# A feed-forward, attention, feed-forward kernel: narrower waits at its start, a reordered second routing, additions moved into the last expert block, and attention maxima in two parts

**Profiler page.** The page is one execution under the profiler, slowest core; times in us unless marked ns, Lnnn a source line. Parts: engine busy times, 40 slices in busy tenths (PEclk is TensorE's granted clock), DMA queues, the critical chain, the costliest instruction groups (busy, mean ns, idle before and its releaser), DMA issues. The chain is left out here.

```text
span 1440.5 us, 28514 instructions
## 1 busy us (share of the span) xinstructions
PE 1249.8 (87%) x7970; PEld 811.8 (56%) x7971; DVE 955.2 (66%) x3291; ACT 696.0 (48%) x1359; POOL 875.8 (61%) x992
## 2 busy tenths in 40 slices
PE   4999988699998658999999999779999989988872
PEld 2556555577766434554555555345656567766651
DVE  5887875355444468999999998366867543346664
ACT  1111110366555439888888888511111146555551
POOL 1465656444787547787777752136666647777773
PEclk9999989799999979999999999879999999999996
DMA  9993223689999713333232310033233268899997
GB/s 366 395 399 133 86 102 115 206 290 297 290 307 292 221 17 44 45 42 44 39 47 40 43 23 1 1 147 120 85 122 108 95 222 278 264 291 352 378 366 247
DMA packets 123974, 250.55 MB, mean 174 GB/s; under 512 B 23168, under 2 KB 72960, under 8 KB 122496
## 3 DMA queue, kind: packets, MB, share of 16 engines
q0 software_dynamic: 55296, 127.71, 30.0%
q1 hardware_dynamic: 61088, 104.89, 21.5%
q10 hardware_dynamic: 7520, 17.14, 3.5%
HBM read 134.58 MB, written 115.08 MB: 173 GB/s over the span
## 5 line engine op out<-in xcount | busy, mean ns | idle before, releaser
L255 POOL DMA_INDIRECT sorted_x<-r_xn,rows x256 | 261.4, 1021 | 192.2 <-DVE rows L355 103.8
L844 POOL DMA_INDIRECT results<-e_y,e_dest x192 | 188.0, 979 | 76.3 <-issue 45.9
L882 PE MATMUL e_p_u<-up,e_xT 128*128 x1536 | 208.3, 279 | 6.7 <-ACT e_hT L938 6.0
L882 PEld LDWEIGHTS e_p_u<-up,e_xT 128*128 128x128 f32 x1536 | 189.2, 194 | 12.6 <-issue 11.9
L1345 POOL DMA_INDIRECT x_res<-results,rows x104 | 165.7, 1593 | 25.7 <-issue 24.8
L1381 DVE TENSOR_REDUCE a_mx<-a_p_s 128x2 f32<-128x512 f32 x256 | 170.1, 683 | 13.8 <-PE a_p_s L1629 13.6
L945 ACT ACTIVATE e_y<-e_p_y 128x512 f32<-128x512 f32 x192 | 114.5, 597 | 127.8 <-DMA results<-e_y,e_dest 68.1
L874 PE MATMUL e_p_x<-ident,e_xt 128*128 128x128 f32 x768 | 127.9, 290 | 48.7 <-DMA e_xt<-sorted_x 45.2
L530 ACT ACTIVATE r_hT<-r_p_g 128x512 f32<-128x512 f32 x64 | 38.2, 597 | 264.8 <-PE r_p_u L576 264.8
L1530 ACT ACTIVATE a_prob<-a_p_e 128x512 f32<-128x512 f32 x256 | 147.5, 605 | 20.1 <-PE a_p_e L1640 18.8
L874 PEld LDWEIGHTS e_p_x<-ident,e_xt 128*128 128x128 f32 x768 | 82.6, 143 | 114.9 <-DMA e_xt<-sorted_x 66.3
(11 more groups left out here) (210 smaller groups left out, 2302.6 us busy)
## 6 DMA issues: line engine op xcount, KB each, us to landing
sorted_x<-r_scratch SPq DMA_DIRECT2D x48, 528.0 KB, 16.3
e_xt<-sorted_x POOLq DMA_DIRECT2D x96, 264.0 KB, 4.6
e_xt<-sorted_x SPq DMA_DIRECT2D x96, 264.0 KB
e_dn<-in_dn SPq DMA_DIRECT2D x384, 64.0 KB, 3.4
results<-e_y POOLq DMA_DIRECT2D x96, 256.0 KB, 3.7
yk<-results ACTq DMA_DIRECT2D x28, 512.0 KB
up<-in_up SPq DMA_DIRECT2D x2, 4096.0 KB, 21.1
up<-in_up SPq DMA_DIRECT2D x8, 1024.0 KB, 5.3
```

The costliest lines, as they stand in the source:

```text
L255: pool.indirect_dma_start(io.sorted_x[:, :], bass.IndirectOffsetOnAxis(ap=st.rows[:, k, t:t + 1], axis=0), xn[:, t, :], None).then_inc(sca ...
L844: pool.indirect_dma_start(io.results[:, :], bass.IndirectOffsetOnAxis(ap=dest[:, i:i + 1], axis=0), y[p % 4][:, j, :], None).then_inc(y_ou ...
L882: last = nc.tensor.matmul(p_u[b][:, j * P:(j + 1) * P], xT[b][:, j, c, :], st.up[:, ds(at[j] + c * 2 * F, 2 * F)], start=(c == 0), stop=(c ...
```

**Starting point.**

| what | value |
|---|---|
| median of three runs | 1446.67 us (1445.32 to 1447.23) |
| the profiled execution's own time, and its span | 1442.32 us, 1440.5 us |
| first normalisation on VectorE ends | 13.50 us (12.12 + 1.38) |
| 24 to 36 us: TensorE, VectorE, ScalarE, GpSimd busy | 11.55, 9.14, 2.85, 0.00 us of 12 |
| 36 to 220 us (first routing) | 172.05, 143.18, 27.56, 107.70 of 184 |
| 560 to 800 us (attention) | 223.81, 220.07, 206.83, 187.37 of 240 |
| maxima reduced by VectorE in that stretch | 156, of 16 a sequence |
| 905 to 960 us (end of attention, start of second routing) | 37.06, 24.43, 18.92, 5.70 of 55 |
| 960 to 1150 us (second routing) | 187.01, 134.11, 26.97, 127.35 of 190 |
| 1425 to 1440 us (last additions and stores) | 0.00, 12.76, 0.00, 0.00 of 15 |
| power of 8 columns, of 4 columns on GpSimd | 1.67, 1.01 us |

**Reference program.**

```python
x = x + 0.5 * ffn(layernorm(x), ...)
x = x + attn(layernorm(x), ...)
x = x + 0.5 * ffn(layernorm(x), ...)

# ffn: 64 experts of hidden width 64, the best 4 per token, and 2 shared experts of hidden width 256
logits = flat @ router_w
_, topk_idx = top_k(logits + router_bias, 4)
topk_scores = take_along_axis(softmax(logits), topk_idx); topk_scores /= topk_scores.sum(-1)
routed = einsum('ne,nef,efd->nd', comb, silu(flat @ wg) * (flat @ wu), wd)
shared = einsum('nsh,shd->nd', silu(flat @ swg) * (flat @ swu), swd)

# attn: 16 query heads, 8 key heads of width 16, rotary embedding
probs = softmax(scores + mask)     # no causal effect beyond the reference's mask rule
out = (probs @ v) @ wo
```

**Modification.** First layer: x is loaded in parts of 4, 4, 8, 8, 8 tiles instead of four of 8, with statistics to match; TensorE and VectorE wait for the first four constants, and for the other nine after the first `up` chunk and the first choice. Second routing: `up(0, 1)` is put directly behind `up(0, 0)`, ahead of the first count. Last layer: the additions and stores of the last two groups move into the expert block, and the block behind it goes. Attention: mean and variance come from the aggregate operation instead of seven small operations on VectorE (and ten on GpSimd for the output statistics); the maxima are split into two bf16 parts instead of three, and one transpose takes those of four heads.

```diff
+        parts = (0, GT, 2 * GT, 4 * GT, 6 * GT, NT)
                 load_x(1)
-                sp.wait_ge(zeros_set, 1)
+                load_x(2)
+                sp.wait_ge(zeros_set, 2)
...
+                first = [dst for dst, src in st.consts[0:4]]
                 for dst, src in st.consts:
-                    act.dma_start(dst, src).then_inc(consts_in, 16)
+                    act.dma_start(dst, src).then_inc(first_in if any(dst is f for f in first) else consts_in, 16)
...
             if first_layer:
-                pe.wait_ge(consts_in, 16 * len(st.consts))
+                pe.wait_ge(first_in, 64)
             flip_x(0, 0)
             flip_x(0, 1)
             logits_of(0)
             if first_layer:
+                up(0, 0)
+                pe.wait_ge(consts_in, 16 * (len(st.consts) - 4))
...
             else:
                 up(0, 0)
+                up(0, 1)
                 count(0)
                 base(0)
                 planes(0)
...
-                    up(g, 1)
                     if g:
+                        up(g, 1)
                         down(g - 1, 1)
...
+                for g in range(EARLY, NG):
+                    for i in range(2 * K):
+                        add_results(g, i)
...
-def combine_and_store(nc, mem, io, st):
...
-    MP = 3
+    MP = 2
...
-                    nc.vector.tensor_copy(part[0], heads).then_inc(mlink, 1)
-                    v.wait_ge(mlink, links + 1)
-                    nc.vector.tensor_tensor(mrest[:, :, :], heads, part[0], ALU.subtract).then_inc(mlink, 1)
-                    v.wait_ge(mlink, links + 2)
-                    nc.vector.tensor_copy(part[1], mrest[:, :, :]).then_inc(mlink, 1)
-                    v.wait_ge(mlink, links + 3)
-                    nc.vector.tensor_tensor(part[2], mrest[:, :, :], part[1], ALU.subtract).then_inc(m_ready, 1)
+                    nc.vector.tensor_copy(mparts[hf][:, :, :, :, 0], heads).then_inc(mlink, 1)
+                    v.wait_ge(mlink, 2 * b + hf + 1)
+                    nc.vector.tensor_tensor(mparts[hf][:, :, :, :, 1], heads, mparts[hf][:, :, :, :, 0], ALU.subtract).then_inc(m_ready, 1)
...
             def spread(b):
                 if there(b):
-                    v.wait_ge(stats_done, TB * b + TB)
-                    variance(v, nc, stats[:, :, :], mean[:, :], apart[:, :], var_eps[:, :], norm_link, 3 * b, var_ready)
+                    for j in range(TB):
+                        nc.vector.bn_aggr(moments[:, j, :], stats[:, j, :]).then_inc(norm_link, 1)
...
+            def out_spread(f, par):
+
+                if there(f):
+                    for j in range(TB):
+                        nc.vector.bn_aggr(out_moments[:, TB * par + j, :], out_st[:, TB * par + j, :]).then_inc(out_stats_done, 1)
...
-                    for u in range(HK):
-                        for q in range(TB):
-                            for r in range(REP):
-                                last = nc.tensor.transpose(p_mT[MROW[r]:MROW[r] + MP, (u * TB + q) * P:(u * TB + q + 1) * P],
-                                                           mparts[hf][:, q, REP * u + r, :], ident_b[:, :])
+                    for q in range(TB):
+                        for r in range(REP):
+                            last = nc.tensor.transpose(p_mT[MROW[r]:MROW[r] + HK * MP, q * P:(q + 1) * P],
+                                                       mparts[hf][:, q, r, :, :].rearrange("p u i -> p (u i)"), ident_b[:, :])
```

More of the change, by code:

```diff
@@ L165, in route_and_shared @@
             x_in = [m.sem(n + f"x_in{i}") for i in range(4)]
+            first_in = m.sem(n + "first_in")
             consts_in = m.sem(n + "consts_in")
@@ L172, in route_and_shared @@
             var_ready = m.sem(n + "var_ready")
-            power_ready = m.sem(n + "power_ready")
             rstd_ready = m.sem(n + "rstd_ready")
@@ L207, in load_x @@
                 def load_x(i):
-                    sp.dma_start(X[:, i * NT // 4 * D:(i + 1) * NT // 4 * D].rearrange("p (t d) -> p t d", d=D),
-                                 io.x[:, i * NT // 4:(i + 1) * NT // 4, :]).then_inc(x_in[i], 16)
+                    a, b = parts[i], parts[i + 1]
+                    if i == 4:
+                        sp.wait_ge(x_in[0], 16)
+                    sp.dma_start(X[:, a * D:b * D].rearrange("p (t d) -> p t d", d=D), io.x[:, a:b, :]).then_inc(x_in[i % 4], 16)
                 load_x(0)
@@ L214, in _ @@
                 load_x(1)
-                sp.wait_ge(zeros_set, 1)
+                load_x(2)
+                sp.wait_ge(zeros_set, 2)
                 for r in range(3):
                     if r == 1:
-                        load_x(2)
                         load_x(3)
+                        load_x(4)
                     rows = io.sorted_x[bounds[r] * P:bounds[r + 1] * P, :].rearrange("(p r) d -> p (r d)", p=P)
@@ L232, in root @@
             def root(i):
-                its = slice(i * NT // 4, (i + 1) * NT // 4)
+                its = slice(parts[i], parts[i + 1])
                 pool.wait_ge(var_ready, i + 1)
@@ L238, in _ @@
                 pool.memset(zeros, 0.0).then_inc(zeros_set, 1)
-                pool.memset(power, -0.5).then_inc(power_ready, 1)
-                pool.wait_ge(power_ready, 1)
+                pool.memset(power, -0.5).then_inc(zeros_set, 1)
+                pool.wait_ge(zeros_set, 2)
                 root(0)
@@ L244, in _ @@
             for g in range(NG):
+                if first_layer and g in (0, 2, 4):
+                    root(g // 2 + 2)
                 if first_layer and (g == 0 or g - 1 in last_group):
@@ L247, in _ @@
                     pool.wait_ge(zeros_out[r], 16 * fills[r])
-                if first_layer and g in (2, 4):
-                    root(g // 2 + 1)
                 if first_layer:
@@ L279, in moments @@
             def moments(i):
-                v.wait_ge(x_in[i], 16)
-                its = slice(i * NT // 4, (i + 1) * NT // 4)
-                for t in range(i * NT // 4, (i + 1) * NT // 4):
+                v.wait_ge(x_in[i % 4], 16 * (i // 4 + 1))
+                its = slice(parts[i], parts[i + 1])
+                for t in range(parts[i], parts[i + 1]):
                     nc.vector.bn_stats(stats[:, t * 6:t * 6 + 6], X[:, t * D:(t + 1) * D]).then_inc(stats_done, 1)
-                v.wait_ge(stats_done, (i + 1) * NT // 4)
+                v.wait_ge(stats_done, parts[i + 1])
                 variance(v, nc, stats.rearrange("p (t c) -> p t c", c=6)[:, its, :], st.mean[:, its], apart[:, its],
@@ L288, in normalise @@
             def normalise(g):
-                if first_layer and g % 2 == 0:
-                    v.wait_ge(norm_link, 3 * (g // 2 + 1))
-                    v.wait_ge(rstd_ready, g // 2 + 1)
+                if first_layer and g * GT in parts:
+                    v.wait_ge(norm_link, 3 * (parts.index(g * GT) + 1))
+                    v.wait_ge(rstd_ready, parts.index(g * GT) + 1)
                 for t in range(g * GT, (g + 1) * GT):
@@ L436, in _ @@
                 moments(1)
-                v.wait_ge(consts_in, 16 * len(st.consts))
+                v.wait_ge(first_in, 64)
                 choose(0)
+                v.wait_ge(consts_in, 16 * (len(st.consts) - 4))
                 for g in range(NG - 1):
@@ L450, in _ @@
                     place_tiles(g)
-                    if g in (2, 4):
-                        moments(g // 2 + 1)
+                    if g in (0, 2, 4):
+                        moments(g // 2 + 2)
                     gate(g, 2)
@@ L649, in _ @@
             if first_layer:
+                up(0, 0)
+                pe.wait_ge(consts_in, 16 * (len(st.consts) - 4))
+            if first_layer:
                 for g in range(NG - 1):
-                    up(g, 0)
+                    if g:
+                        up(g, 0)
                     if g:
@@ L806, in _ @@
                 store_sums(EARLY - 1)
+                for q in range(4):
+                    sp.wait_ge(y_out[q], NPAIR // 4 * 32)
+                for h in range(2):
+                    sp.wait_ge(summed, GT * K * (NG - 3) + 2 * K * (h + 1))
+                    for j in (2 * h, 2 * h + 1):
+                        sp.dma_start(st.yk[(NG - 1) % 2][:, j, :, :], io.token_results[(NG - 1) * GT + j, :, :]
+                                     .rearrange("p (k d) -> p k d", k=K)).then_inc(got[(NG - 1) % 2][h], 16)
+                sp.wait_ge(st.stored, 16 * (EARLY + 2 * (NG - EARLY)))
             else:
@@ L977, in _ @@
                 take_results(NG - 2, GT - 1)
+                for g in range(EARLY, NG):
+                    for h in range(2):
+                        t = g * GT + 2 * h
+                        act.wait_ge(summed, GT * K * g + 2 * K * (h + 1))
+                        act.dma_start(io.out[:, t:t + 2, :], X[:, t * D:(t + 2) * D].rearrange("p (o d) -> p o d", o=2))\
+                            .then_inc(st.stored, 16)
             else:
@@ L1166, in attention @@
```

(73 more changed lines are left out.)

**Effect.** Change in run time: -0.42%.

The changed kernel takes 1440.28 us (median of 13 runs, 1435.6 to 1444.91) against 1446.67 us (median of 13 runs of the kernel before beside them): a ratio of 0.9958, 95% interval 0.9943 to 0.9974, so 6 us faster (4 to 8), where 20 were forecast. The profiled execution after took 1444.91 us, the slowest of its 13, and its span is 1443.1 us; beside the profiled 1442.32 us of before it even looks slower. The two profiles' totals can therefore not be compared, only their stages. The two expert blocks, whose work up to the last results is untouched, alone are 9 us longer after: 229.6 and 251.3 us before, 232.6 and 257.4 after (first transposes to last down matmul).

A forecast was written before the change was run, and what follows sets the result against it. The prediction gave each of four places its own bound, with VectorE pacing attention. Its terms, -6.4 - 13 + 3.2 - 4 = -20.2 us, gave 1426.5 us; it predicted 1427 us, range 1415 to 1438.

The forecast's parts named there:

- Start: First routing: first transposes wait for four constants, not thirteen, and start near 11.2 us; gain 6.4 us, arriving whole.
- Attention: Attention stages: split maxima, fewer transposes and aggregates free VectorE 1.2 us, TensorE 0.8; 0.8 us a stage counted, 13 us over 16 blocks.
- Second routing: Second routing: the chunk ahead of the first count delays the count and the chain behind it; loss 3.2 us.
- End: After the last results: sixteen of 32 additions run while results land; loading the last group shows, so 4 of 6.4 us remain.
- The rival forecast: Attention: an aggregate costs about 0.6 us instead of 0.13, VectorE gains 1 us a stage, about 1455 us; slower 0.05.

**Why the prediction was right in its direction and three times too large.**

The kernel became faster, by 6 us instead of the forecast 20. The main cause of the measured gain is attention: with the attention part alone put into the old kernel it took 1434.46 us against 1446.37, ratio 0.9921 (0.9894 to 0.9949), and the time from the first reduction of scores to the second routing's first normalisation fell from 413.6 to 402.0 us. The rest of the change gave 2 us at the two places where 10 were expected, and cost 5 to 7 us at a third, where 3 were expected.

- **Start, forecast -6.4 us: the step that failed is that this head start would arrive whole at the end of the first routing, because TensorE is 93% busy there.** The wait for four constants and the smaller first chunk did what was said, and more: the first transposes start at 9.87 instead of 17.62 us. (The forecast of 11.2 is not what its parts give: 13.50 less 1.36 less 0.66 is 11.5. The rest of the gain is the halved load, which let the statistics begin at 5.18 instead of 6.63 us.) But at the end of the first routing only 0.5 us were left (256.71 against 257.22). The change also moves the statistics of tiles 8 to 15 into the first group, ahead of the row computation on VectorE, and TensorE's next transposes wait for just that: 3.44 us idle, then until about 46 us transposes, logits and a chunk at half pace, with a granted clock of 0.54 between 36 and 47 us, mostly the lower level of 1.2 GHz. With the statistics moved behind the row computation the wait was 0.44 us, the clock 1.00, and the scatter ended at 249.8 us instead of 254.4 to 254.6 in two runs with the changed start that are otherwise alike there. That TensorE was 93% busy over the first routing said nothing of its order: an operation put in front of a short dependent chain on VectorE stopped it although VectorE was free for a fifth of that time (before, 143 of 184 us busy). The Trainium skill ("TensorE: Matmul & The Clock Gate", Part 1) names two levels of this clock and gives the lower one to an engine that has been idle. The trace agrees at this place, with 0.54 after 3.44 us of idling and 1.00 after 0.44 us; a later wait of 2.54 us in the same run with the statistics moved was followed by 1.00 as well.
- **Attention, forecast -13 us: right in mechanism for the maxima, not for the aggregates, and near in size partly by luck.** The time from the first reduction of scores to the second routing became 11.4 us shorter. 0.8 us a stage were forecast and 0.65 measured (24.63 to 23.98), and from the first to the last reduction 9.8 us (384.7 to 374.9); the other 1.6 us lie behind the stages, where nothing was forecast. With only the maxima in two parts put into the old kernel a stage became 0.50 us shorter, with only the aggregates 0.09. The aggregates' own cost was estimated well (0.16 us each; 0.25 us a pair were forecast), but with the whole change VectorE waits 0.6 us a stage for the power on GpSimd, which now has an addition of 0.2 us in front of it. Whether this wait alone ate what the aggregates freed is not shown: it grew with the maxima alone too (0.2 us a stage). What the aggregates did give lies behind attention: about 1 us between attention's last addition and the second routing's first normalisation (5.01 us before, 4.07 after).
- **Second routing, forecast +3.2 us for a chunk of matmuls put ahead of the first count: right in mechanism, too small.** With the early chunk put back the stage took 220.4 us as before, with it 225.2 to 227.0. The second count came 3.2 us later, as forecast. What the sum put at nothing is what the longer wait does next: 7.23 us idle instead of 1.93, and the chunk behind it takes 3.45 us instead of 1.98.
- **End, forecast -4 us: the step that failed in size is that loading the last group would show for only 2.4 of the 6.4 us that sixteen additions take.** The loads take 5.0 us from issue to the first addition and 0.46 us more for the second half, so they show for 5.5. On average of three profiles with the new end and four with the old one it saves 1.5 us (15.0 against 16.5). With a quarter of the bytes the end shrank to 12.9 us, so it is these loads that set it.

The sum of what was measured, -0.5 - 11.4 + 4.8 - 1.5 = -8.6 us with the lowest price of the chunk, and -6.8 with the highest (6.6), stands beside 4 to 8 us from the ratio; the expert blocks, which scatter by several us from profile to profile, are left out of it. The rival forecast, that an aggregate costs 0.6 us and makes attention slower, did not come true: it costs 0.16 us.

**What to carry to other kernels.**

In this kernel a wait that was shortened at the head of a pipeline was worth only what got past the first place where the pipeline waits again: follow the gain through the next two groups, and look at what the same change puts ahead of the next group's dependent chain. On an engine whose order is fixed, filling an idle gap with work that is longer than the gap delays the chain that everything behind waits for. Work taken out of the last stage uncovers the transfers that it hid, so price these from their own issue to their landing.

**What the runs showed of the hardware.**

A wait of TensorE can cost more than its length: after 3.44 us of idling the same 16 logits matmuls took 3.67 us instead of 2.00, eight transposes 1.94 instead of 1.07 and four chunk matmuls 3.44 instead of 1.94 (granted clock 0.54 instead of 1.00). Not every wait did: after 2.54 us in the run with the statistics moved the clock stayed at 1.00. Four loads of 512 KB behind the last scatter, the first two of which the first addition needs, let it start 5.0 us after their issue, four of 128 KB 3.2 us: a quarter of the bytes, but two thirds of the time.
